# Top-p graph network on one core: last-step weights multiplied ahead, R one tile ahead, logits of step 0 in one place

**Profiler page.** How to read it: one execution, slowest core, us unless ns; L and a number is a source line. 1 busy time by engine, 2 the same in 40 slices (tenths; PEclk the granted TensorE clock), 3 DMA queues, 4 the chain that set the end, 5 groups by cost and what they waited for, 6 DMA issues and landing times.

```text
span 4006.9 us, 47324 instructions
## 1 busy us (share of the span) xinstructions
PE 3014.4 (75%) x13650; PEld 1511.8 (38%) x13650; DVE 2670.6 (67%) x5183; ACT 1946.2 (49%) x3106; POOL 551.6 (14%) x787
## 2 busy tenths in 40 slices
PE   4579977999999999955376667677767676776676
PEld 3334434444444444432132333333323332333333
DVE  4476677667666766742877677677767776776671
ACT  3334433444445445423365545654665565456541
POOL 3300101011011111100012210111121101111111
PEclk9689998999999999978687888888888888888888
DMA  4211221122212212214010100110100011001100
GB/s 161 78 45 66 77 75 51 68 75 80 82 62 79 83 61 79 85 40 161 7 44 26 35 26 26 43 35 26 39 33 32 26 43 35 26 26 43 35 25 28
DMA packets 101760, 217.32 MB, mean 54 GB/s; under 512 B 25524, under 2 KB 42164, under 8 KB 94897
## 3 DMA queue, kind: packets, MB, share of 16 engines
q1 hardware_dynamic: 101552, 215.44, 15.8%
HBM read 136.17 MB, written 79.23 MB: 54 GB/s over the span
## 4 chain that ended last, share of the span: by engine, by line
issue 48%; PE 33%; POOLq 6%; DVE 4%; POOL 3%; ACT 2%; another core or an unknown queue 1%; DMA 1%; SPq 1%; DVEq 0%; ACTq 0%
PE pZ L1017 4%; PE pT L1062 4%; PE pA L1079 4%; PE pA L1080 4%; PE pA L1081 4%; PE pR L1081 3%; PE pR L1079 3%; PE pR L1080 3%; PE pL L1052 2%; POOL xah L410 2%; PE pT L1071 2%; POOLq L427 1%; POOLq L423 1%; POOLq L429 1%
## 5 line engine op out<-in xcount | busy, mean ns | idle before, releaser
L736 DVE SCALAR_TENSOR_TENSOR masked<-E,cols 128x3327 bf16<-128x3327 f32 x212 | 793.7, 3744 | 16.0 <-issue 0.5
L546 ACT ACTIVATE ring<-pT 128x512 f16<-128x512 f32 (+1 forms) x546 | 307.3, 567 | 912.4 <-PE pT L1062 903.5
L1079 PE MATMUL pA<-XA,ring 128*128 128x512 f16 x1352 | 527.4, 390 | 0.0
L1080 PE MATMUL pA<-XA,ring 128*128 128x512 f16 x1352 | 524.3, 388 | 0.0
L1081 PE MATMUL pA<-XA,ring 128*128 128x512 f16 x1352 | 523.0, 387 | 0.0
L1052 PE MATMUL pL<-K,qs 128*128 128x512 bf16 (+1 forms) x1092 | 295.6, 415 | 225.9 <-DVE E L723 181.2
L723 DVE TENSOR_SCALAR_CACHE_REDUCE E<-pL 128x512 f32<-128x512 f32 (+1 forms) x364 | 229.1, 653 | 353.9 <-PE pL L1052 346.2
L1071 PE MATMUL pT<-ring,minus_eye 128*128 128x512 f16 (+1 forms) x546 | 212.9, 390 | 294.0 <-ACT ring L546 294.0
L1062 PE MATMUL pT<-ident,E 128*128 128x128 f32 x1352 | 220.6, 293 | 261.1 <-DVE cols L945 189.9
L1017 PE MATMUL pZ<-U,xT 128*128 128x512 f32 x832 | 395.4, 620 | 18.7 <-ACT xT L450 18.7
L552 ACT ACTIVATE ring<-pT 128x512 f16<-128x512 f32 (+1 forms) x546 | 307.9, 564 | 71.3 <-PE pT L1071 71.3
(11 more groups left out here) (179 smaller groups left out, 4658.2 us busy)
## 6 DMA issues: line engine op xcount, KB each, us to landing
AD<-rt_dram SPq DMA_DIRECT2D x26, 1664.0 KB, 6.7
AD<-in_adj_dram SPq DMA_DIRECT2D x25, 1663.5 KB
rt_dram<-ring SPq DMA_DIRECT2D x156, 256.0 KB, 2.0
zt<-h_plus_z SPq DMA_DIRECT2D x52, 256.0 KB, 2.7
h_plus_z<-XN SPq DMA_DIRECT2D x26, 256.0 KB, 2.1
xa_next<-xah SPq DMA_DIRECT2D x26, 256.0 KB, 2.1
h_plus_z<-zt SPq DMA_DIRECT2D x26, 256.0 KB, 2.0
XA<-xa_next SPq DMA_DIRECT2D x2, 3328.0 KB, 20.8
```

The costliest lines, as they stand in the source:

```text
L546: nc.scalar.activation(ring[slot][:, 0:m, 0:P], pT[bank][:, 0:m, :], ACT.Copy).then_inc(hi_made, 1)
L736: nc.vector.scalar_tensor_tensor(out=choice[:, 0:N], in0=E[par][:, 0:N], scalar=c["t"], in1=E[par][:, 0:N], op0=ALU.is_gt, op1=ALU.mult, a ...
L1079: nc.tensor.matmul(acc[:, :], whi, xhi, start=(b == 0), stop=False)
L1080: nc.tensor.matmul(acc[:, :], whi, xlo, start=False, stop=False)
```

**Starting point.**

| | before |
|---|---|
| median of 3 runs | 4008.07 us (4002.39 to 4011.19) |
| profiled execution | 4008.7 us, span 4006.9 us |
| TensorE (PE) busy | 3014.4 us, 75% |
| VectorE (DVE) busy | 2670.6 us, 67% |
| ScalarE (ACT) busy | 1946.2 us, 49% |
| GpSimd (POOL) busy | 551.6 us, 14% |
| mean granted TensorE clock | 0.89 of full speed |

**Computes.**

```python
h = jnp.maximum(_layernorm(x), 0.0)
S = adj + eye(n);  R = S / clip(S.sum(axis=1, keepdims=True), 1e-12)
Z = 0;  Xf, Xa = h, h
U1s, U2s = ((U1_0, U1_1), (U2_0, U2_1))
for s in range(2):
    logits = (Xa @ W1) @ W2 @ (Xa @ W3).T
    A = softmax over the top-p entries of each row of logits   # p = 0.9
    Xf = R @ Xf
    Xa = A @ Xa
    Z = Z + (Xf @ U1s[s] + Xa @ U2s[s])
Y = h + Z
out = x + layernorm(Y) * gamma + beta
```

**Patch.** Z is written as R (h U1_0 + R h U1_1) + Xa1 U2_0 + A2 (Xa1 U2_1). Phase 0 makes P = h U1_1 and Q = h U1_0 for every tile, scaled by norms of the weights. Step 0 multiplies R with P (kept in XB), adds Q, and stores the sum t; it multiplies the new rows of Xa with U2_0 (into Z) and with U2_1 (B, stored). Step 1 multiplies A with B and R with t, and has no product with U and no turn of x. In step 0 the groups of R run one tile ahead of those of A; R of tile 0 stands before the loop. TensorE makes the seven logits chunks of step 0 behind group 8, and VectorE takes them between the window and the threshold. In step 1 the masked tile goes into a buffer EM of its own, the turned A into a ring of 7, and the logits come between the turns. R of tiles 0 and 1 is multiplied before step 1's loop.

```diff
@@ sync
+            def rows_of_step0(i):
+                sp.wait_ge(g_taken, i + 1)
+                sp.dma_start(row_block(h_plus_z, i), zt[0][:, :]).then_inc(z_stored, 16)
+                sp.wait_ge(b_lo, i + 2)
+                sp.dma_start(row_block(b_next, i), xah[:, :]).then_inc(b_stored, 16)
+                store_qk(1, i, T + i, qk_parts, qk_stored[0])
...
@@ scalar
+            def take_PQ(i, j, par):
+                act.wait_ge(p_made, i + 1)
+                nc.scalar.activation(XB[:, bass.ds(i, 1), 0:D].rearrange("p o d -> p (o d)"), pP[par], ACT.Copy,
+                                     scale=e[:, 0:1]).then_inc(p_hi, 1)
...
+                nc.scalar.activation(q0_stage[par], pQ[par], ACT.Copy, scale=e[:, 0:1]).then_inc(q0_taken, 1)
...
+            def step1(i, j, par):
+                for q in range(NG + 1):
...
+                if has(i, 2):
+                    exp(1, i + 2, par, 0)
+                    exp(1, i + 2, par, 1)
+                    for k in range(LEVELS):
+                        level(i + 2, par, k)
...
@@ vector
-                nc.vector.scalar_tensor_tensor(out=e, in0=flagged, scalar=1.0, in1=e, op0=ALU.mult, op1=ALU.mult,
-                                               accum_out=c["kept"])
+                nc.vector.scalar_tensor_tensor(out=e if s == 0 else EM[:, 0:N], in0=flagged, scalar=1.0, in1=e, op0=ALU.mult,
+                                               op1=ALU.mult, accum_out=c["kept"])
...
+            def step0(i, j, par):
+                def between(k):
+                    if k == 0 and not is_tile(i, 0):
+                        add_G(i - 1)
+                        lo_of_B(i - 1)
+                    if k == 1:
+                        add_T(i, par)
+                    if k == 3:
+                        adj_recip_of(i + 1)
+                    if k == "window" and has(i, 2):
+                        dve.wait_ge(turned, group(i, par, NG)[0])
                         take_logits(0, i + 2, par)
...
+            def sum_Z(i, j, par):
+                z = zt[par]
+                dve.wait_ge(z1_in[par], 16 * (j + 1))
+                dve.wait_ge(R_done, i + 1)
+                nc.vector.scalar_tensor_tensor(out=z[:, :], in0=acc_R[par], scalar=from_R, in1=z[:, :], op0=ALU.mult, op1=ALU.add)
+                dve.drain()
+                dve.wait_ge(A_done, i + 1)
+                nc.vector.scalar_tensor_tensor(out=z[:, :], in0=acc_A[par], scalar=from_A[par], in1=z[:, :], op0=ALU.mult,
+                                               op1=ALU.add)
+                dve.drain()
+                mean_and_variance(z[:, :], y_moments[par])
+                dve.sem_inc(z_summed, 1)
+
+            def step1(i, j, par):
+                if has(i, 2):
+                    take_logits(1, i + 2, par)
+                if not is_tile(i, 0):
+                    sum_Z(i - 1, j if par else j - 1, 1 - par)
...
                     search(1, i + 1, 1 - par, between, LEVELS)
...
@@ tensor
-            def add_z(n, U, first):
...
+            def times(acc, xT, U, done):
                 for c in range(DC):
-                    last = nc.tensor.matmul(pZ[:, :], xT[:, c, :], U[:, c, :], start=(first and c == 0),
-                                            stop=(not first and c == DC - 1))
-                last.then_inc(z_added, 1)
+                    last = nc.tensor.matmul(acc, xT[:, c, :], U[:, c, :], start=(c == 0), stop=(c == DC - 1))
+                last.then_inc(done, 1)
...
+            def phase0(i, j, par):
+                if has(i, 1):
                     turn_h(i + 1, 1 - par)
                 pe.wait_ge(xT_made, i + 1)
                 query_key(i, par)
...
+                times(pP[par], stage[par][0], Ua, p_made)
...
+                times(pQ[par], stage[par][0], Ub, q0_made)
+                query_W2(i, par)
...
+            def step0(i, j, par):
+                of_chunks = {8: range(NCH)}
+                for m in range(PERIOD if has(i, 1) else NG + 2):
+                    n, slot, bank = group(i, par, m)
+                    if m == 0:
+                        pe.wait_ge(mask_made, i + 1)
...
+                    if m < NG:
+                        turn(n, bank, m, E[par])
+                    elif has(i, 1):
+                        turn(n, bank, m - NG, AD)
...
+                    if 2 <= m < NG + 2:
+                        product(n, slot, m - 2, pA[:, :], XA)
+                    else:
+                        product(n, slot, (m - 2) % NG, pR[:, :], XB)
+                    if m in of_chunks and has(i, 2):
+                        logits(0, i + 2, j + 1, par, of_chunks[m])
+                    if m == 9:
+                        turn_Xa(i)
+                    if m == 10:
+                        times_U2_0(i)
+                    if m == 11:
+                        query_W2(T + i)
+                    if m == 12:
+                        times_U2_1(i)
...
+            multiply_R(0, 0)
+            multiply_R(1, 1)
...
+            def step1(i, j, par):
+                if has(i, 2):
+                    logits(1, i + 2, j + 1, par, (0, 1))
+                pe.wait_ge(mask_made, T + i + 1)
+                for q in range(NG + 1):
+                    if q < NG:
...
+                        turn_blocks(q % 2, q, EM, turned1)
+                    if q >= 1:
+                        pe.wait_ge(hi_made1, i * NG + q)
+                        subtract_hi((q - 1) % 2, wide_ring[q - 1], q - 1, hi_taken1)
+                    if has(i, 2) and q + 2 < NCH:
+                        logits(1, i + 2, j + 1, par, (q + 2,))
+                if not isinstance(i, int) or i >= 2:
+                    pe.wait_ge(z_summed, i - 1)
+                for q in range(NG):
+                    pe.wait_ge(lo_left1, i * NG + q + 1)
+                    last = products(acc_A[par], lambda b: (wide_ring[q][:, b % GB, 0:P], wide_ring[q][:, b % GB, P:2 * P]), XA, q)
+                last.then_inc(A_done, 1)
+                if not is_tile(i, 0) and has(i, 1):
+                    pe.wait_ge(z_summed, i)
+                    multiply_R(i + 1, 1 - par)
```

More of the change, by code:

```diff
@@ L136, in build_top_p_gnn @@
         OWN = 2
+        q0_stage = [E[i][:, 2 * D:3 * D] for i in range(2)]
+        ones = E[1][:, 3 * D:3 * D + P]
         halving = sb("halving", [P, ALL_PASSES], f32)
@@ L202, in build_top_p_gnn, with tiles, is_tile, has @@
         x_chunks = (range(0, 4), range(4, 2 * J1 + 2), range(2 * J1 + 2, T - 1))
[L204 to L218, removed]
+        full = (T - 1) * P
+        def tiles(engine, body):
+            body(0, 0, 0)
+            body(1, 0, 1)
+            with engine.Fori(1, PAIRS - 1) as j:
+                body(j * 2, j, 0)
+                body(j * 2 + 1, j, 1)
+            body(T - 2, PAIRS - 1, 0)
+            body(T - 1, PAIRS - 1, 1)
+        def is_tile(i, k):
+            return isinstance(i, int) and i == k
+        def has(i, ahead):
+            return not isinstance(i, int) or i + ahead < T
+        def row_block(dram, i):
+            return dram[bass.ds(i, 1), :, :].rearrange("o p d -> (o p) d")
+        PERIOD = 2 * NG
+        assert PERIOD % 2 == 0 and 2 * PERIOD % RING == 0 and NG + 4 <= PERIOD
+        def group(i, par, m):
+            k = par * PERIOD + NG + m
+            return i * PERIOD + NG + m, k % RING, k % 2
+        def is_store(k, slot):
+            return k % PERIOD < NG and k % RING == slot
+        def stores_per_pair(slot):
+            return sum(is_store(k, slot) for k in range(2 * PERIOD))
+        def stored_by(j, par, m, slot):
+            return j * stores_per_pair(slot) + sum(is_store(k, slot) for k in range(par * PERIOD + NG + m - RING + 1))
         @block.sync
         def _(sp):
-            full = (T - 1) * P
             def load_w():
@@ L259, in _, with load_k @@
             store_h(0, 0)
             tiles(sp, phase0)
-            for par in range(2):
-                sp.wait_ge(h_stored[par], 16 * (T // 2))
+            store_q0(T - 1, 1)
+            def load_k(s):
+                for rows, part, K in ((0, 0, K12), (DA, 1, K12), (0, 0, K13), (DA, 2, K13)):
+                    sp.dma_start(K[rows:rows + DA, :], k_dram[s, :, part, :]).then_inc(k_in, 16)
             def load_q(s, i, par):
@@ L266, in load_q @@
                              q_dram[s, bass.ds(i, 1), :, :].rearrange("o r c -> (o r) c")).then_inc(q_in[par], 16)
[L268 to L276, removed]
-                else:
[L278 to L309, removed]
-                else:
-                    sp.wait_ge(y_done, i + 2)
-                    if last:
-                        sp.dma_start(out[full:N, :], x_rows[0:TAIL, :]).then_inc(out_stored, 16)
-                    else:
-                        sp.dma_start(out[bass.ds(i * P, P), :], x_rows[:, :]).then_inc(out_stored, 16)
@@ new lines, in _ @@
+            for par in range(2):
+                sp.wait_ge(qk_stored[par], 64 * (PAIRS + 1))
+            load_k(0)
+            load_q(0, 0, 0)
+            load_q(0, 1, 1)
```

(290 more changed lines are left out.)

607 lines of the change are left out of this document (291 added, 316 removed).

**Predicted.** VectorE and its waits were taken to bound the last step, TensorE step 0. The sum 4008 - 312 - 25 - 25 + 70 = 3716 us gave a forecast of 3715 us, between 3610 and 3840 us.

**After the run.** Run time stayed within half a per cent, up by 0.35%.

The changed kernel takes 4017.2 us (median of 10 runs, 4011.41 to 4019.08) against 4003.14 us before (10 runs): ratio 1.0035, 95% interval 1.0025 to 1.0045. It is slower by a third of a per cent, small but clear of the interval, where 7% faster was forecast. The profiled execution has a span of 4012.0 us against 4006.9. Nothing stood still, though: one stretch lost 288 us and the others won 283 us.

The account below looks back on a forecast made before the run.

Parts of the forecast that it names:

- 70 us for this stretch: Ahead of step 0: two added products with U a tile, partly hidden, plus loads of U and the norms, add 70 us.
- at most 5 us a product: Ahead of step 0: 8 overlapping records of 620 ns each make a product with U cost at most 5 us.
- The window quoted: Ahead of step 0: TensorE is busy only 49 of 120 us, so part of the added products hides.
- The warning written into the prediction: Strongest way to a slower kernel, about 4300 us; first stretch bound by added products, 10 us a tile (+260); slower 0.05.
- The other two parts of that warning: TensorE stands 8 us a tile at step 0's logits (+208); last step gains only 5 us a tile (-125).
- Last step: VectorE's waits for the last U product and ScalarE's levels go; 79.8 to 67 us a tile, 312 us saved.
- Step 0: TensorE is the limit, loses one turn of x, may stand at the logits; tiles counted as even.
- The ends: Behind the last A no product with R and U follows: some 25 us saved.
- The 25 us for R of tile 0: R of tile 0 moves into step 0's first search, where TensorE waits: 25 us saved.

**Why the forecast of a faster kernel was wrong.**

**The main cause.** The change moved two products a tile into the stretch that normalizes x, and tied them in so that every tile ran through all engines one after the other: ScalarE copied P only behind the next tile's W2 result, VectorE made P's low part ahead of the next h, and TensorE could not begin without that h. The stretch up to the first mask grew from 226.2 to 514.1 us (+287.9), which ate the 283 us won everywhere else. With ScalarE's copies of P and Q moved ahead of query and key, and nothing else changed, the first mask came at 357.6 us and the kernel took 3855.6 us, 3.8% under the kernel before. So 156 of the 288 us went with the order alone. A tile became 6.8 us shorter: TensorE's idle time fell from 5.1 to 0.6 us, and its busy time from 11.1 to 8.8 us, with the granted clock up from 0.81 to 1.00. Leaving out three quarters of the two products as well took 83 us more (first mask at 274.8 us). The split depends on what goes first: with the same products left out and the order as in the change, the first mask came at 369.8 us, which makes the products worth 144 us and the order then 95 us. Of the 239 us that both remove, some 61 need order and products together. The remaining 49 us no run removed; with both done, 40 of them lie ahead of the last tile's h (made at 186.6 us against 147.1 before), 9 behind it.

**The step that failed.** The prediction added 70 us for this stretch, where 288 us were lost: at most 5 us a product, partly hidden because TensorE was busy only 49 of 120 us there. The price of a product nearly held (5.22 and 3.60 us in the tile shown); the hiding did not. The estimate had three faults. The window quoted, 120 to 240 us, was mostly not the stretch: phase 0 was taken to end near 250 us, but the last tile's h is made at 147 us before, and behind it come the first logits and search. In the right window TensorE was busy 75 of 118 us, so there was less to hide in. And a busy share says nothing of whether work can slip into the gaps. Whether it can is read from the order of each engine, which the changed kernel's code gives: who waits for whom around one tile. The round as the trace then showed it has 11.7 us of TensorE (turn, query and key, both products, W2), 1.2 us of ScalarE's copies and 3.8 us of VectorE's low part, statistics and h, one behind the other: 16.7 us. The range was drawn around a sum that lacked this. The warning written into the prediction (the first stretch bound by the products at 10 us a tile, +260 us) came near the 288 us in size, but by chance: it had the products' own time as the bound, and TensorE in fact stood idle 5.1 us a tile. The other two parts of that warning, TensorE standing 8 us a tile in step 0 and a last step that gains only 5 us a tile, did not come (0.8 and 7.8 us), and its terms add up to 4351 us, where about 4300 was written.

**Last step: right in mechanism, too large.** The prediction said that VectorE's waits for the last product and for ScalarE's levels would go, and they went. It forecast 79.8 to 67 us a tile, 312 us in all; measured from the first mask of the step to the last, 185.6 us were won. From the step's third mask to its last, 78.3 us a tile became 70.5. The pair of tiles read before was a long one (79.8 against a mean of 78.3). The prediction's reading of it also passed over a third wait, in the kernel before, ahead of that for ScalarE's levels:

```profile
2919.18 0.16 DVE L916 TENSOR_TENSOR cols<-more_cols 128x1 f32<-128x1 f32 x1 [3.29 <-issue]
```

It comes every second tile, where VectorE's loop turns (3.1 to 3.3 us). Before, it was largely covered: the wait for the levels behind it was shorter (5.16 us, against 9.33 in a tile without it), and a tile with it took 1.4 us more than one without. It stayed in the changed kernel, 2.9 to 3.2 us in front of the first logits, where nothing covers it, and such a tile takes 3.0 us more. The wait behind the flag that VectorE reads back grew from 1.35 us to 3.0 to 4.3 in most tiles (mean 3.6). The logits between the turns took 9.6 to 10.4 us against 6.2 to 7.2, where 2 us more had been allowed. What makes the two "issue" waits, and why the second grew, was not tried.

**Step 0: better than forecast.** It was counted as even, with the fear that TensorE would stand at the seven chunks made in one place. It stands 0.8 us a tile there (5.6 us in seven tiles). The tile went from a mean of 59.2 to 56.7 us in the steady part: TensorE's busy time fell from 56.6 to 55.6 us a tile and its idle time from 2.6 to 1.1 us. The likely reasons are one turn of x less and R a tile ahead; no run took them apart. Over 24 masks 70 us were won, 10 of them in the first tile.

**The ends.** Behind the last mask 19 us were won where 25 were forecast. The 25 us for R of tile 0 did not appear: tile 0 of step 0 became 10 us shorter (46.3 against 56.4 us from its mask to the next), but from the last tile's h to the first mask the changed kernel takes 96 us, the kernel before 79.

**What to carry to other kernels.**

When work is moved into a stretch that looks idle, walk one tile through every engine's order there and add up the closed round, before any busy share is looked at. An idle engine in a software pipeline may be idle because the round is closed, and then added work is paid in full, while the waits stay: here three quarters of the two products, 5.9 us of TensorE's busy time a tile, cost 5.9 us a tile inside the round, and its wait of 5.1 us was the same with them and without. If a moved result is consumed by an engine that also feeds the next tile, take it off that path: let it be copied first, or used one tile later; here either was worth 156 or 148 us up to the first mask.

**What the runs showed of the hardware.**

In the closed round TensorE's clock fell: with 5.1 us of waiting a tile the granted clock was 0.81 of full speed on average, between its levels of 1.2 and 2.4 GHz; in the tile shown the first product behind the wait took 5.22 us, the second 3.60. With ScalarE's copies moved ahead TensorE waited 0.6 us a tile, the clock was 1.00 and both products took 3.60 us. So mending the order also shortened the work.

The last tile has 127 rows, and its load of the adjacency rows is slow in both kernels. In the changed kernel's timeline VectorE waits for what hangs on it:

```profile
1988.50 0.16 DVE L820 TENSOR_TENSOR cols<-more_cols 128x1 f32<-128x1 f32 x1 [56.13 <-ACT AD L581]
```

and ahead of that GpSimd, which adds the identity to it, waits for the load itself, in the same kernel:

```profile
1982.90 0.45 POOL L462 TENSOR_TENSOR AD<-AD,ident 128x128 f32<-128x128 f32 x1 [72.65 <-DMA AD<-in_adj_dram]
```

Issued at 1916.94 us, its 1650.5 KB landed by 1982.9, in 66 us or 25 GB/s, while in the kernel before ScalarE stood 52.28 us for the same load. Windows of the changed kernel, first while a tile of 128 rows is loaded, then in the load of the 127 rows (the last two columns are the mean busy share of 16 DMA engines and GB/s):

```profile
1352.00:1358.00 6.00, 6.00 (x34) 3.23 (x32) 4.64 (x6) 2.42 (x5) 0.00 (x0) 1.00 0.85 297
1936.00:1944.00 8.00, 0.00 (x0) 0.00 (x0) 0.00 (x0) 0.00 (x0) 0.00 (x0) 0.50 0.06 27
```

The Trainium skill, DMA: Bandwidth & Descriptors, section Why a DMA increments its semaphore by 16 and not by 1, has a rule for it: the number of DMA engines that share a transfer is at most 16 and must divide its number of partitions, so that 127 partitions go to a single one. The trace agrees: a share of 0.06 is one engine of 16, at 27 GB/s against 297. No run here loaded these rows another way.
